# GpSimd takes over the normalisation and adds in two chains; ScalarE does the first batch's norms; VectorE writes maxima into six score slots per step

## The diff under test

The multiplication by the inverse denominators goes from VectorE (four pieces) to GpSimd (one instruction of 128 x 1024), within the high half of the next step. GpSimd adds even and odd key chunks in two chains, and joins them at the end of each half: six adds and one join, where seven adds stood. VectorE writes minus the maxima into the slot of the second unit of a part as well (key chunks 3, 5 and 7), where the slot was released by VectorE itself; by the lists this is 41 units, and TensorE leaves their fourth product out. The sixteen norm instructions of the first batch go from VectorE to ScalarE, as scale and bias with a small vector of shifts that VectorE makes.

```diff
@@ part_items @@
-    items += norm_items(s, part)
     items += beside
     if part % 4 < 3:
-        items.append(("fill", *units_of(s, part + 1)[0]))
+        items += [("fill", *u) for u in units_of(s, part + 1)]
...
-    if s == STEPS - 1 and part in (1, 2):
-        items.append(("norms", 2 - part))
+    if s == STEPS - 1 and part in (1, 2, 3):
+        items.append(("norms", part))
...
+FILLED_BY_DVE = [item[1:] for n, item in enumerate(ALL_ITEMS)
+                 if item[0] == "exp" and item[2] in (3, 5, 7) and item[1:] != (0, 3, 0) and ALL_ITEMS[n - SLOTS][0] in ("max", "k", "q")]
...
@@ scores, on TensorE @@
-                ahead = item[1:] in FILLED
+                ahead = item[1:] in FILLED + FILLED_BY_DVE
                 if not ahead:
                     terms.append((minus_rows, max_rows_of[p]))
...
@@ exp, on ScalarE @@
-                        act.wait_ge(summed[before % 2][1 - half], adds_done(before, kc))
+                        act.wait_ge(summed[before % 2][1 - half], tile_added(before, kc))
...
+            def early_norms(which, dst, done):
+                for j in range(KCH):
+                    act.activation(dst[:, j, :], residual[:, j, :], ACT.Identity, bias=shift[:, which, j:j + 1],
+                                   scale=rstd[:, which, j:j + 1]).then_inc(done, 1)
...
@@ VectorE @@
-            def normalise(s, piece):
-                cols = slice(piece * PIECE, (piece + 1) * PIECE)
-                dve.wait_ge(inv_loaded, s * 32 + 32)
-                dve.tensor_tensor(attn_out[:, s, cols], attn_out[:, s, cols], inv_sb[:, cols], ALU.mult).then_inc(normalised, 1)
+            def fill(unit_item):
+                _, s, kc, half = unit_item
+                n = ALL_ITEMS.index(("exp", s, kc, half))
+                dve.wait_ge(*release(ALL_ITEMS[n - SLOTS]))
+                dve.wait_ge(plane_loaded, 16 * (2 * s + half) + 16)
+                dve.tensor_scalar(slots[n % SLOTS][:, :], max_planes[half][:, :], -1.0, None, ALU.mult).then_inc(filled_in_by_dve, 1)
...
@@ GpSimd @@
             def add(s, kc, half):
-                before = probs[0] if kc == 1 else sums[s % 2][half]
+                even = sums[s % 2][half]
+                chain = odd_sum if kc % 2 else even
+                own = summed[s % 2][half]
                 pool.wait_ge(exped, unit(s, kc, half) + 1)
...
-                if kc > 1:
-                    pool.wait_ge(summed[s % 2][half], adds_done(s, kc) - 1)
-                pool.tensor_tensor(sums[s % 2][half][:, :, :], before[:, :, :], probs[kc][:, :, :],
-                                   ALU.add).then_inc(summed[s % 2][half], 1)
+                elif kc > 3:
+                    pool.wait_ge(own, tile_added(s, kc - 2))
+                first = probs[kc - 2] if kc < 4 else chain
+                pool.tensor_tensor(chain[:, :, :], first[:, :, :], probs[kc][:, :, :], ALU.add).then_inc(own, 1)
+
+            def join_chains(s, half):
+                even, own = sums[s % 2][half], summed[s % 2][half]
+                pool.wait_ge(own, sums_made(s, half) - 1)
+                pool.tensor_tensor(even[:, :, :], even[:, :, :], odd_sum[:, :, :], ALU.add).then_inc(own, 1)
+
+            def normalise(s):
+                pool.wait_ge(inv_loaded, s * 32 + 32)
+                pool.tensor_tensor(attn_out[:, s, :], attn_out[:, s, :], inv_sb[:, :], ALU.mult).then_inc(normalised, 1)
 
             for s in range(STEPS):
                 for half in range(2):
                     last_half = (s, half) == (STEPS - 1, 1)
-                    for kc in range(1, KCH - 2 if last_half else KCH):
+                    for kc in range(2, KCH - 2 if last_half else KCH):
+                        if half == 1 and s > 0 and kc == (4 if last_half else 6):
+                            normalise(s - 1)
                         add(s, kc, half)
+                    join_chains(s, half)
```

More of the change, by code:

```diff
@@ L75 @@
 UNFILLED = ((0, 2, 0), (STEPS - 1, 4, 0), (STEPS - 1, 4, 1))
-PIECES = 4
-PIECE = S // PIECES
 def units_of(s, part):
@@ L92, in beside_values @@
     return items + FFN_ITEMS.get((s, part), [])
[L95 to L104, removed]
 def part_items(s, part):
@@ L133, in step_items @@
     return items
-NO_SLOT = ("join", "hidden", "pv", "o", "inv", "norms", "norm", "fill")
+NO_SLOT = ("join", "hidden", "pv", "o", "inv", "norms", "fill")
 def numbered(items, first):
@@ L165, with filled_up_to, tile_added, sums_made @@
           if item[0] == "exp" and item[2] in PREFILLED and item[1:] not in UNFILLED and ALL_ITEMS[n - SLOTS][0] in WHOLE_SLOT]
[L168 to L175, removed]
+FILLED_BY_DVE = [item[1:] for n, item in enumerate(ALL_ITEMS)
+                 if item[0] == "exp" and item[2] in (3, 5, 7) and item[1:] != (0, 3, 0) and ALL_ITEMS[n - SLOTS][0] in ("max", "k", "q")]
+def filled_up_to(turn, units):
+    return len([u for u in units if 2 * u[0] + u[2] <= turn])
+def tile_added(s, kc):
+    return s // 2 * (KCH - 1) + (kc - 1 if kc > 1 else kc + 1)
+def sums_made(s, half):
+    return s // 2 * (KCH - 1) + (KCH - 3 if (s, half) == (STEPS - 1, 1) else KCH - 1)
 def build(nc, x, tables, w_in, wo_in, small_in, next_b, fc_in, out):
@@ L210, in build @@
         rstd = sb("rstd", [128, 2, KCH])
+        shift = sb("shift", [128, 2, KCH])
         residual = sb("residual", [128, NCH, C])
@@ L224, in build @@
             sums = [[sb(f"sums{p}{half}", [128, 2, BANK], F32, att) for half in range(2)] for p in range(2)]
+            odd_sum = sb("odd_sum", [128, 2, BANK], F32, att)
             den_sb = sb("den_sb", [128, BANK], F32, att)
@@ L304, in build @@
         rows_loaded = sem("rows_loaded")
-        rows_stored, plane_loaded, filled_in = sem("rows_stored"), sem("plane_loaded"), sem("filled_in")
+        rows_stored, plane_loaded = sem("rows_stored"), sem("plane_loaded")
+        filled_in, filled_in_by_dve = sem("filled_in"), sem("filled_in_by_dve")
         summed = [[sem(f"summed_{p}_{half}") for half in ("low", "high")] for p in ("even", "odd")]
@@ L317, in build @@
         ln_stats, ln_aggr, ln_std, ln_rstd = (sem(n) for n in ("ln_stats", "ln_aggr", "ln_std", "ln_rstd"))
+        shifted = sem("shifted")
         n2_made = sem("n2_made")
@@ L374, in spread @@
                 if s > 0:
-                    sp.wait_ge(normalised, PIECES * s)
+                    sp.wait_ge(normalised, s)
                 for h in range(2):
@@ L400, in max_rows @@
                 if i > 1:
-                    sp.wait_ge(filled_in, filled_up_to(i - 2))
+                    sp.wait_ge(filled_in, filled_up_to(i - 2, FILLED))
+                    sp.wait_ge(filled_in_by_dve, filled_up_to(i - 2, FILLED_BY_DVE))
                 sp.dma_start(max_planes[half][:, :], rows_dram[half:half + 1].rearrange("a h n -> a (h n)").partition_broadcast(128)
@@ L550, in ffn_item @@
                 if kind == "wo":
-                    pe.wait_ge(normalised, PIECES * PAIRS)
+                    pe.wait_ge(normalised, PAIRS)
                     pe.wait_ge(wo_loaded, 16)
@@ L596, in denominators @@
                 for half in range(2):
-                    pe.wait_ge(summed[s % 2][half], adds_done(s, KCH - 1))
+                    pe.wait_ge(summed[s % 2][half], sums_made(s, half))
                 for half in range(2):
@@ L607, in last_denominators @@
                 parts = [sums[s % 2][half]]
[L608 to L611, removed]
+                pe.wait_ge(summed[s % 2][half], sums_made(s, half))
+                if half == 1:
                     pe.wait_ge(joined, 1)
@@ L679, in _ @@
                         pe.wait_ge(filled_in, FILLED.index(item[1:]) + 1)
+                    elif item[0] == "exp" and item[1:] in FILLED_BY_DVE:
+                        pe.wait_ge(filled_in_by_dve, FILLED_BY_DVE.index(item[1:]) + 1)
                     else:
@@ L698, in _ @@
             pe.wait_ge(*release(ALL_ITEMS[-2]))
-            pe.wait_ge(normalised, PIECES * (STEPS - 1))
+            pe.wait_ge(normalised, STEPS - 1)
             late_wo(0)
@@ L848, in _ @@
                         ln_sqrt(0)
+                    elif item == ("norms", 2):
+                        act.wait_ge(shifted, 2)
+                        early_norms(1, normed2, n2_made)
+                    elif item == ("norms", 3):
+                        early_norms(0, h1n, n1_made)
                     if n is not None:
@@ L877, in late_xa @@
                     xa_copy(1, half, late_slot)
-            act.wait_ge(summed[(STEPS - 1) % 2][1], adds_done(STEPS - 1, 1))
+            act.wait_ge(summed[(STEPS - 1) % 2][1], tile_added(STEPS - 1, 1))
             gelu_hidden(0)
@@ L1010, in add_and_stats @@
                     dve.bn_aggr(mv[:, j, :], stats[:, j, :]).then_inc(ln_aggr, 1)
[L1012 to L1025, removed]
@@ L1027, in normalise, with ln_inverse, ln_shift @@
-            def normalise(s, piece):
-                cols = slice(piece * PIECE, (piece + 1) * PIECE)
-                dve.wait_ge(inv_loaded, s * 32 + 32)
```

(43 more changed lines are left out.)

## The program it belongs to

```python
def _L0_attn_ref(x, Wq, Wk, Wv, Wo):            # x: 2 x 1024 x 128, 8 heads of 64
    q, k, v = (proj(Wq), proj(Wk), proj(Wv))
    dots = jnp.einsum('bhqd,bhkd->bhqk', q, k) * scale
    attn = jax.nn.softmax(dots, axis=-1)
    out = jnp.einsum('bhqk,bhkd->bhqd', attn, v)
    ...
    out = jnp.einsum('bne,ce->bnc', out, Wo)
    return out + x

h = tok(x)                                       # embedding, short convolution, relu
h = h + attn(layernorm(h))
h = h + ffn(layernorm(h))                        # ffn normalises its input once more;
                                                 # 8 experts, two gelus; everything float32
```

## Where the time went without the edit

| | before |
|---|---|
| device time, median of 3 runs | 429.06 us (428.35 to 430.16) |
| the profiled execution's own time | 427.83 us |
| its span | 426.0 us |
| TensorE (PE) busy | 400.8 us (94%) |
| VectorE (DVE) busy | 282.2 us (66%) |
| GpSimd (POOL) busy | 279.0 us (65%) |
| ScalarE (ACT) busy | 249.3 us (59%) |
| chain that ended last, by engine | PE 66%, DVE 26%, DMA 4%, ACT 2% |

### One profiled run, no edit

The page is one execution under the profiler, slowest core; times in us unless marked ns, Lnnn a source line. Parts: engine busy times, 40 slices in busy tenths (PEclk is TensorE's granted clock), DMA queues, the critical chain, the costliest instruction groups (busy, mean ns, idle before and its releaser), DMA issues.

```text
span 426.0 us, 6530 instructions
## 1 busy us (share of the span) xinstructions
PE 400.8 (94%) x2518; PEld 237.4 (56%) x2518; DVE 282.2 (66%) x346; ACT 249.3 (59%) x331; POOL 279.0 (65%) x138
## 2 busy tenths in 40 slices
PE   8998999999999999998999899999999849999996
PEld 7865454545454445454545545445448425469995
DVE  1898755565796588568957875796585994444422
ACT  1466657576757647575657475757652724534763
POOL 3080498979968995999599959977994674700011
PEclk9999999999999999999999999999999979999999
DMA  7001010101210220031022401240322014000001
GB/s 236 2 1 31 20 47 6 51 0 52 52 49 3 93 52 7 9 93 51 1 52 50 150 0 53 51 150 1 84 54 114 0 52 148 2 1 15 14 25 51
DMA packets 28507, 20.49 MB, mean 48 GB/s; under 512 B 21276, under 2 KB 23708, under 8 KB 28476
## 3 DMA queue, kind: packets, MB, share of 16 engines
q1 hardware_dynamic: 27900, 19.09, 16.3%
q10 hardware_dynamic: 576, 0.98, 0.7%
HBM read 18.77 MB, written 1.17 MB: 47 GB/s over the span
## 4 chain that ended last, share of the span: by engine, by line
PE 66%; DVE 26%; DMA 4%; ACT 2%; SPq 1%; issue 1%; DVEq 0%; ACTq 0%
PE slot L578 18%; PE acc_o L590 18%; DVE half_maxes L959 10%; DVE attn_out L1031 9%; PE slot L516 8%; PE slot L525 3%; PE acc_o L648 3%; PE slot L637 3%; DVE normed L1024 2%; PE acc_o L483 2%; PE slot L504 2%; DMA residual<-in_x 2%; PE slot L601 1%; ACT slot L822 1%; DVE k_rest L954 1%; DMA max_plane<-rows_scratch 1%
## 5 line engine op out<-in xcount | busy, mean ns | idle before, releaser
L1154 POOL TENSOR_TENSOR sums<-sums,probs 128x1024 f32<-128x1024 f32 x94 | 224.2, 2385 | 56.8 <-ACT probs L770 45.6
L959 DVE TENSOR_REDUCE half_maxes<-slot 128x2 f32<-128x1024 f32 x128 | 155.9, 1222 | 80.6 <-PE slot L516 80.6
L770 ACT ACTIVATE probs<-slot 128x1024 f32<-128x1024 f32 x128 | 124.6, 1024 | 95.0 <-PE slot L578 95.0
L590 PE MATMUL acc_o<-probs,v_all 128*64 128x512 f32 x512 | 124.7, 609 | 0.0
L516 PE MATMUL slot<-k_round,q_round 64*128 64x512 f32 x256 | 58.5, 460 | 9.0 <-DVE half_maxes L959 8.7
L590 PEld LDWEIGHTS acc_o<-probs,v_all 128*64 128x64 f32 x512 | 31.5, 137 | 59.9 <-issue 40.4
L516 PEld LDWEIGHTS slot<-k_round,q_round 64*128 64x128 f32 x256 | 23.6, 183 | 69.3 <-issue 46.3
L1031 DVE TENSOR_TENSOR attn_out<-attn_out,inv_sb 128x256 f32<-128x256 f32 x28 | 53.9, 1932 | 6.1 <-DMA inv_sb<-inv_scratch 6.1
L578 PE MATMUL slot<-q_round,k_round 64*128 64x512 f32 x256 | 52.1, 403 | 2.6 <-ACT slot L822 1.7
L1154 POOL TENSOR_TENSOR sums<-probs 128x1024 f32<-128x1024 f32 x16 | 38.3, 2392 | 22.2 <-ACT probs L770 22.2
L578 PE MATMUL slot<-q_round,k_rest 64*128 64x512 f32 x256 | 50.4, 389 | 0.0
(11 more groups left out here) (108 smaller groups left out, 378.6 us busy)
## 6 DMA issues: line engine op xcount, KB each, us to landing
max_plane<-rows_scratch SPq DMA_DIRECT2D x16, 512.0 KB, 3.7
inv_sb<-inv_scratch SPq DMA_DIRECT2D x14, 256.0 KB, 3.9
max_rows_of<-maxes SPq DMA_DIRECT2D x128, 0.5 KB, 2.0
v_all<-in_fc SPq DMA_DIRECT2D x4, 512.0 KB, 5.5
fc_late<-in_fc SPq DMA_DIRECT2D x4, 512.0 KB, 5.3
residual<-in_x SPq DMA_DIRECT2D x2, 512.0 KB, 6.0
out_h<-probs SPq DMA_DIRECT2D x8, 128.0 KB, 1.8
v_all<-in_w ACTq DMA_DIRECT2D x3, 256.0 KB, 7.5
```

The lines of the kernel that those rows point to most:

```text
L590: last = pe.matmul(acc_o[head_rows(h), cols], v_all[:, s, kc, head_rows(h)], probs[unit(s, kc, half) % TILES][:, h, :], start=(kc == 0), s ...
L770: act.activation(probs[u % TILES][:, :, :].rearrange("p h n -> p (h n)"), slot[:, :], ACT.Exp, scale=SCALE).then_inc(exped, 1)
L959: dve.reduce_max(half_maxes[:, :, qc, keys], slot[:, :].rearrange("p (h n) -> p h n", h=2), AX.X).then_inc(maxed, 1)
L1154: pool.tensor_tensor(sums[s % 2][half][:, :, :], before[:, :, :], probs[kc][:, :, :], ALU.add).then_inc(summed[s % 2][half], 1)
```

## On the chip

Change in run time: -2.6%.

| | before | after |
|---|---|---|
| device time, median of 4 runs | 429.11 us | 418.02 us (417.44 to 418.45) |
| ratio to before | | 0.974 (95% interval 0.971 to 0.976) |
| profiled execution's span | 426.0 us | 415.7 us |
| VectorE (DVE) busy | 282.2 us | 269.1 us |
| GpSimd (POOL) busy | 279.0 us | 292.6 us |

What follows compares the result with a forecast made beforehand. TensorE mostly set the 40 us step; GpSimd was to become the limit at about 36.5 us. Six steps saving 23 us, step 0 1 us and step 7 5 us gave 429 - 29 = 400 us, range 391 to 411.

Steps and rivals of the forecast that it cites:

- The multiplication moved from VectorE to GpSimd: In the attention steps, four VectorE pieces take 7.7 us a step; 3 us of that was estimated to lengthen the step.
- The norms of the first batch moved to ScalarE: In step 7 eight norms hold VectorE for 10.37 us while TensorE waits; on ScalarE 5 us were expected back.
- The fills on VectorE: In a part of about 4 us, two maxima and a 1.2 us fill take 3.7 us, tight but behind TensorE.
- The 0.24 us per product left out: Each fourth score product left out saves TensorE about 0.24 us, not 0.39 us; six in a step are 1.4 us.
- GpSimd as the new limit at 36.5 us a step: In the steps, GpSimd's 15 instructions, about 36.5 us with gaps, exceed TensorE's 35.6 us and become the limit.
- The way to the other side: Fills wait for GpSimd, 2 us or more, six times a step; step above 40 us, time 432 us; slower given 0.05.

## Afterwards

### Why the prediction was right about the direction and wrong about the size

The forecast was 400 us, range 391 to 411; measured were 418.02 us against 429.11 us before. The main cause of the shortfall: VectorE's fills into the second score slots, which let TensorE leave out 41 products, were counted as a gain of about 6 us and are a loss of 9.3 us. That is 15 of the 18 us that are missing. With the fills taken out alone the kernel takes 408.76 us.

**The multiplication moved from VectorE to GpSimd: right, a little too large.** The forecast took four pieces a step off the path and counted 3 us of a step of 40.0 us, 18 us in six steps. With the move and without the fills the step measured 37.7 us, so 2.3 us, about 14 us in six steps. The whole of it lies in the four parts in which a piece stood: 22.2 us before (191.37 to 213.55 us), 19.9 us with the move and without the fills (225.34 to 245.22 us). The move was not run by itself, but the same is left by subtraction: the kernel without the fills is 19.6 us faster than before (428.32 us in those runs), and 5.5 us of it are the norms. It is the largest gain of the change. The two chains of adds have no part in it: with one chain in place of two the time was the same, 408.44 us.

**The norms of the first batch moved to ScalarE: right in size, with luck in it.** Forecast 5 us, measured 5.5 us (put back on VectorE, the changed kernel takes 423.51 us). The forecast saw only TensorE's wait, 5.8 us before. It left out two things that nearly cancel. With the norms put back, TensorE came out of the wait at half its clock (0.50 granted from 344 to 350 us), which cost 2.6 us more in its next two groups of products. And on ScalarE the norms stand before the exponentials and delay them by 2.1 us.

**The fills on VectorE: the step that failed.** The forecast said that a fourth product left out saves TensorE 0.24 us, and that two maxima and a fill, 3.7 us in a part of about 4, are tight but behind TensorE. About 6 of its 29 us came from there: 23 us for six steps, of which the multiplication was 18, and 1 us in step 0. The price of the fill was right, 1.226 us against the 1.2 us assumed. The test was wrong: it compared a sum of busy time with the length of the part. What counts is how VectorE's reductions, the fill and TensorE's products wait for one another through three slots. With the fills a step was 39.3 us in place of 37.7, 1.6 us longer, in two places.

About 1.1 us of it is the part behind the rounding of q. There the fill's slot comes free only when VectorE has made q's rest, TensorE's scores wait for the fill, and nearly its whole 1.23 us was added: from one product with the values to the next the part took 5.26 us (163.58 to 168.84 us), against 4.16 us with the fills out. The other 0.5 us or so is the closed loop of reduction, fill, reduction and maxima product. In the changed kernel it closed in 4.29 us (two reductions of 1.23 us, a fill of 1.22 us, a maxima product of 0.50 us, a small reduction at times, and the passing of semaphores), more than the 4.12 to 4.16 us that such a part takes without fills.

**The 0.24 us per product left out: wrong as well, and this was hidden behind the first.** With the fills written over only 32 of the 1024 columns, at 0.193 us each and all 41 products still left out, the time was 407.5 us in one run and the step 37.7 us, the same as with the 41 products made and no fills. The six score products of a part are over before the reduction of its first maximum, and the second maxima product needs that slot. Products spaced by 0.24 us were the right reading of TensorE's price. But with one product less the next one starts late and holds TensorE longer, 0.20 us together, since it waits for VectorE's reduction.

**GpSimd as the new limit at 36.5 us a step: not reached.** Its 15 instructions of 2.39 us are 35.9 us, under every step measured. No run here had a step short enough to bring it onto the path.

**The way to the other side, that fills wait for GpSimd as the pieces of the multiplication did, at 2 us or more: did not occur.** All 41 fills took 1.221 to 1.229 us while GpSimd was busy most of the time. The Trainium skill, page "VectorE: DVE Perf Modes", section "Why PSUM operands drop a tier", says that an operand in PSUM keeps a float32 instruction in the single-rate mode, and page "SBUF — State Buffer", section "Who interferes with whom", that an instruction with one SBUF input outside the two-port modes does not contend with GpSimd. The trace agrees, with 1.226 us for a fill from SBUF to PSUM. The time that this forecast gave, 432 us, was 14 us too high, but there is a loss from the fills all the same, by another road: with the fills alone on the kernel before, the time was 442.8 us (438.9 to 446.2).

The sum, by the runs: about -14 us for the multiplication, -5.5 us for the norms, +9.3 us for the fills and 0 for the two chains make -10.3 us. It adds up by construction, as the multiplication's share was found by subtraction. The measured -11.1 us differs from it by 0.8 us because the kernel before had a median of 429.11 us beside the changed kernel and of 428.32 us beside the other runs.

### What to carry to other kernels

Work put on an engine that is 65% busy is free only if it lies in no loop of waits. Follow one buffer round: the order of the receiving engine's program, the slot that its result frees, and what the other engine does with that slot, and add these up before comparing with the length of a part. A saving on the busiest engine needs the same test: here a product of 0.24 us left out shortened a part by at most 0.03 us. A wait of the busiest engine can cost more than its length: here TensorE's clock was 0.50 for some 6 us around the end of its wait, which cost 2.6 us on top of 4.9. And when a change has several parts, the gain of the whole says nothing for each: here two parts gave 19 us, one gave nothing, and one took 9 us back.

### What the runs showed of the hardware

A VectorE instruction with both inputs in SBUF waited while GpSimd added. The one add of two probability tiles that VectorE makes near the end, 128x1024, took 1.226 us before the change, when GpSimd was idle, and 2.758 us after it, with an instruction of GpSimd from 362.21 to 364.57 us beside it. What the change took off VectorE in one place it met again there.

```profile
L998 DVE TENSOR_TENSOR sums<-probs 128x1024 f32<-128x1024 f32 x1 | 2.8, 2758 | 0.6 <-ACT probs L769 0.6
```

The Trainium skill, page "SBUF — State Buffer", section "Who interferes with whom", states that such an instruction contends with a GpSimd instruction that reads SBUF; these two durations agree with it. The norms on VectorE, with one tensor from SBUF, were slowed as well: in the kernel before, eight took 10.37 us beside GpSimd's adds and the next eight 2.13 us with GpSimd idle. On ScalarE eight norms took 3.18 us with GpSimd busy beside them, and the 41 fills from SBUF into PSUM took 1.221 to 1.229 us.

TensorE's granted clock was 1.00 through the steps before and after the change (60 to 300 us) and fell where TensorE had stood idle for the norms: in the kernel before it was idle from 343.4 to 349.2 us, and the clock was 0.50 from 347 to 353 us; with the norms put back on VectorE in the changed kernel, idle from 339.3 to 344.2 us and 0.50 from 344 to 350 us. Eight transposes took 1.94 us at the lower level and 1.09 us at the full one.
